# A feed-forward's activation sums in SBUF: whole rows of 448 columns, or token block by token block

## The diff under test

The axes of `tz` are put in another order: the token block comes first, and within a block lie the three sums, the two parts, the four 128-row chunks and 112 tokens. Its size stays. The matmuls of j = 2, 4, 5 read it as four runs of 112 columns, 10,752 bytes apart in a partition; ScalarE and VectorE write it in the same four runs.

```diff
-        tz = sb("tz", [P, 3, 2, KH, BW], F32R)
+        tz = sb("tz", [P, BT, 3, 2, KH, TS], F32R)
...
         def moving(j, u, c):
             if j in (2, 4, 5):
-                return tz[:, (None, None, 1, None, 0, 2)[j], u, c, :]
+                return tz[:, :, (None, None, 1, None, 0, 2)[j], u, c, :]
             t, k = ((0, 0), (0, 1), None, (1, 0), None, None, (1, 1))[j]
             return zh[:, t * BT:(t + 1) * BT, u, k * KH + c, :]
...
         def t_place(i, u, c):
-            return quadrant(1, u, c) if i == T3 else four(tz[:, i, u, c, :])
+            return quadrant(1, u, c) if i == T3 else tz[:, :, i, u, c, :]
```

## What the kernel has to compute

```python
x = x + xattn(layernorm(x), ctx_2048, mask)        # 8 x 224 tokens, D = 1024
h0 = layernorm(x)
h = rmsnorm(h0, ln2_w)
gate_pre = h @ W_in_base.T + mod * (h @ A) @ B     # mod from a self-attention, rank 16
gate = silu(gate_pre)                              # F = 4096
up = h @ W_up_base.T
out = x + h0 + (gate * up) @ W_down.T
```

## The kernel as it stood

| | |
|---|---|
| time, median of 3 | 2709.93 us (2709.82 to 2719.52) |
| the profiled execution's own time | 2723.59 us |
| its span | 2721.8 us |
| TensorE matmul busy | 2630.0 us, 97% |
| TensorE weight load busy | 2324.9 us, 85% |
| VectorE busy | 1809.6 us, 66% |
| ScalarE busy | 1050.0 us, 39% |
| chain that ended last, on TensorE | 63% of the span |
| of it, line 1234 (the seven products) | 40% |
| of it, line 1256 (down projection) | 22% |

### Its profile

How to read it: one execution, slowest core, us unless ns; L and a number is a source line. 1 busy time by engine, 2 the same in 40 slices (tenths; PEclk the granted TensorE clock), 3 DMA queues, 4 the chain that set the end, 5 groups by cost and what they waited for, 6 DMA issues and landing times.

```text
span 2721.8 us, 41863 instructions
## 1 busy us (share of the span) xinstructions
PE 2630.0 (97%) x13464; PEld 2324.9 (85%) x13464; DVE 1809.6 (66%) x3464; ACT 1050.0 (39%) x2037; POOL 665.3 (24%) x479
## 2 busy tenths in 40 slices
PE   6999997999999999999999999998999999999999
PEld 3888886898989888888888888887888888888887
DVE  4877764777767666656665666577666666666656
ACT  3556553666656532322232223223232223222321
POOL 0011102100000043232323232323333332323231
PEclk8999998999999899999999999999999999999999
DMA  7877769000000031121112111244112111211122
GB/s 246 252 237 244 234 219 317 31 23 25 24 25 23 10 125 67 48 70 55 63 47 70 58 60 47 70 151 164 63 56 70 48 62 55 70 48 63 54 70 78
DMA packets 90798, 254.53 MB, mean 94 GB/s; under 512 B 9334, under 2 KB 33878, under 8 KB 90686
## 3 DMA queue, kind: packets, MB, share of 16 engines
q1 hardware_dynamic: 85054, 227.44, 25.3%
q0 software_dynamic: 5632, 25.69, 2.7%
HBM read 218.98 MB, written 34.12 MB: 93 GB/s over the span
## 4 chain that ended last, share of the span: by engine, by line
PE 63%; DVE 1%; DMA 1%; issue 1%; ACT 0%; POOL 0%; SPq 0%; DVEq 0%; ACTq 0%
PE ps_d L1256 22%; PE ps_z L1234 10%; PE ps_y L1234 10%; PE ps_w L1234 10%; PE ps_x L1234 10%; DMA z_first<-zT_dram 1%; PE ps_w L1242 0%; PE ps_y L1242 0%; DMA w_raw<-in_w_in 0%; DVE w L1409 0%; DVE wd L1413 0%; PE ps_z L1212 0%; DMA wd_raw<-in_w_down 0%; PE ps_y L1212 0%; PE ps_x L1212 0%
## 5 line engine op out<-in xcount | busy, mean ns | idle before, releaser
L1256 PE MATMUL ps_d<-wd,hid 128*128 128x512 f32 x2688 | 619.3, 391 | 2.6 <-issue 2.6
L1256 PEld LDWEIGHTS ps_d<-wd,hid 128*128 128x128 f32 x2688 | 506.6, 189 | 108.4 <-issue 3.0
L1174 POOL TENSOR_TENSOR w_raw<-w_raw,ln 128x1024 f32<-128x1024 f32 x128 | 241.6, 1909 | 859.3 <-DMA w_raw<-in_w_up 516.2
L1452 DVE TENSOR_TENSOR out_acc<-ps_d,out_acc 128x512 f32<-128x512 f32 x448 | 308.6, 689 | 167.6 <-PE ps_d L1256 163.7
L1315 ACT ACTIVATE wd<-wd_raw 128x1024 fp32r<-128x1024 f32 x64 | 67.9, 1061 | 575.6 <-PE ps_d L1256 467.8
L1409 DVE TENSOR_TENSOR w<-w_raw,w 128x512 fp32r<-128x512 f32 x257 | 201.3, 784 | 16.5 <-ACT w L1310 16.5
L1310 ACT ACTIVATE w<-w_raw 128x512 fp32r<-128x512 f32 x257 | 157.0, 623 | 116.1 <-POOL w_raw L1174 90.6
L1328 ACT ACTIVATE gate<-gate 128x448 f32<-128x448 f32 x128 | 74.0, 578 | 268.6 <-DVE gate L1421 268.6
L686 POOL TENSOR_TENSOR w_raw<-w_raw,s_tmp 128x512 f32<-128x512 f32 x65 | 87.1, 1339 | 305.3 <-DVE w L1409 304.7
L431 PE MATMUL ps_s<-z_first 128*112 128x376 f32 x768 | 142.7, 342 | 5.6 <-DVE low L589 3.1
L461 PE MATMUL ps_r<-z_last,pT 128*112 128x512 f32 (+1 forms) x576 | 143.7, 409 | 1.8 <-DVE pT L575 1.8
(11 more groups left out here) (236 smaller groups left out, 5078.7 us busy)
## 6 DMA issues: line engine op xcount, KB each, us to landing
w_raw<-in_w_in SPq DMA_DIRECT2D x66, 512.0 KB, 4.2
w_raw<-in_w_up SPq DMA_DIRECT2D x64, 512.0 KB, 4.2
wd_raw<-in_w_down SPq DMA_DIRECT2D x64, 512.0 KB, 5.1
ctT_raw<-in_ctxT SPq DMA_DIRECT2D x64, 375.0 KB, 7.6
ctx_raw<-in_ctx SPq DMA_DIRECT2D x40, 512.0 KB, 8.0
zT_dram<-z_last POOLq DMA_DIRECT2D x16, 896.0 KB, 5.4
z_first<-zT_dram SPq DMA_DIRECT2D x16, 896.0 KB, 12.2
xa<-in_x SPq DMA_DIRECT2D x16, 448.0 KB, 8.4
```

The costliest lines, as they stand in the source:

```text
L1174: nc.gpsimd.tensor_tensor(raw[:, i], raw[:, i], keep["ln2"][:].unsqueeze(2).to_broadcast([P, DC, P]), ALU.mult).then_inc(weights.scaled, 1)
L1256: last = nc.tensor.matmul(ps_d[(2 * k + at) % 4][:], hid[:, g, u, j * P:(j + 1) * P], wd[:, g, v, h * 512:(h + 1) * 512], start=(g == 0 an ...
L1452: nc.vector.tensor_tensor(part, ps_d[(2 * k + at) % 4][:], part, ALU.add).then_inc(added, 1)
```

## Measured

New time over old: 0.9978, so close to no change.

| | before | after |
|---|---|---|
| time, median | 2711.48 us (22 runs) | 2705.74 us (22 runs) |
| lowest to highest | 2703.84 to 2719.52 us | 2697.51 to 2712.07 us |
| span of the profiled execution | 2721.8 us | 2708.6 us |

The ratio is 0.9978, with a 95% interval of 0.9969 to 0.9987: 3.5 to 8.4 us less. The gain is small and clear of the noise, though single runs of the two kernels overlap widely.

The account below looks back on a forecast made before the run. TensorE, nearly always busy in the feed-forward, was taken as the bound; 192 tz products at 0.03 us less gave 2709.9 - 5.8 = 2704 us. It predicted 2704.5 us, range 2701 to 2711.5.

Parts of the forecast that it names:

- That TensorE sets the pace: Feed-forward: TensorE busy 819.80 of 820 and 825.15 of 830 us, so start-to-start changes enter the end time one for one.
- That the kernel before already showed both forms side by side: Feed-forward products: z_first read in four runs of 112 takes 2.44 to 2.45 us, tz in one run 2.47 us.
- that the sums would fall to the distance of the other operand: Feed-forward: all 192 tz products fall to the distance of z_first, about 0.03 us less each.
- That it would be the form of the read and not where `tz` lies, its weights or the order of the products: tz products: run form gives the gain; nearest rival, place, weights or order, leaves 2710 us; no chance of its own given.
- The size of the term: tz matmuls, 2304 or 192 products of 12: 192 x 0.03 = 5.8 us less, 2 to 3 ns a matmul.
- the sum of the prediction: Whole kernel: the tz products' 5.8 us off 2709.9 us, giving 2704 us.
- That nothing is owed to the writes of `tz`: Writes of tz: a few dozen instructions on two engines that are not the limit, already in a four-block view; given nothing.
- The fear that far jumps cost something: tz reads: three farther jumps might cost 3 ns a matmul, 6.9 us on top, 2717 us; no chance of its own.

## Looking back

### Why the prediction was right, and where a term was off

**That TensorE sets the pace, so that its distances go into the time one for one: right.** It was busy 819.8 and 819.9 of 820 us in a long stretch of the feed-forward before and after, and did 3878 matmuls in that window in place of 3862. A step of the feed-forward loop fell from 54.30 to 54.06 us.

**That the kernel before already showed both forms side by side, and that the sums would fall to the distance of the other operand: right.** The products that read `z_first` in four runs took 2.44 to 2.45 us, those that read `tz` in one run 2.47 to 2.48 us. After the change all take 2.44 to 2.45 us, and the distances of single matmuls of `tz` follow those of `z_first` position by position. One comparison in the kernel before was sharper than the prediction used: the operand of j = 3 is also a sum, written by ScalarE and VectorE like the others, but in the place of a quarter of `z_first` (`t_place` puts it there). Read in four runs, its products took 203.8 ns a matmul already before, so that nothing there speaks for a price of being a sum.

**That it would be the form of the read and not where `tz` lies, its weights or the order of the products: left open in the prediction, now shown for this kernel.** This is the main cause of the measured 5.7 us (ratio 0.9978, 0.9969 to 0.9987): a float32 matmul of 448 columns whose moving operand is one run started the next one 206.5 ns later on the mean of a step, and in four runs 203.5 ns later. With weights and order unchanged, and the sums kept in their old bytes and only the blocks within them parted, a step took 54.06 us and the ratio was 0.9982 (0.9970 to 0.9994). With nearly every operand moved but each still one run, a step took 54.30 us and the ratio was 1.0006 (0.9993 to 1.0020). Not parted from the form was the distance between the starts of consecutive chunks' operands, 448 bytes in both layouts of four runs and 1,792 or more in those of one run.

**The size of the term: right for the matmuls it counted, but somewhat small.** The prediction took 0.03 us a product from a few starts printed to 0.01 us, and so 192 x 0.03 = 5.8 us. The starts of all steps give 0.036 us a `tz` product, or 3.0 ns a matmul, at the upper end of its "2 to 3 ns", and 192 x 0.036 = 6.9 us. The means of both forms in the trace of before, 206.5 and 203.5 ns, would have given the same. Another 0.023 us a step, 0.7 us in all, came off the matmuls around the `tz` products, which the prediction did not count. Together a step is 0.24 us shorter, and 32 x 0.24 = 7.7 us. The measured difference of the medians, 5.7 us, lies by the sum of the prediction, but its interval of 3.5 to 8.4 us holds both numbers. The agreement to a tenth is luck. The predicted time, 2704.5 us against 2705.74 us measured, is lower in part because it started from 2709.9 us, the median of three runs, where 22 runs gave 2711.48 us.

**That nothing is owed to the writes of `tz`: right.** ScalarE's copies from PSUM took 544 to 546 ns in the median before and 544 to 545 ns after, VectorE's subtractions 624 to 625 ns and 625 ns.

**The fear that far jumps cost something: unfounded.** Blocks 1,792 and 10,752 bytes apart gave the same step of 54.06 us. The Trainium skill, "Advanced Engine Details and Errata", SBUF Cachelines, says that accesses that change their 16-byte line each time pay, and those that hit a line at least twice do not. The runs agree as far as they reach: a run of 112 float32 is 28 such lines, read to the end before the jump, and three jumps brought no loss in any layout at 448 or 512 columns.

**What the prediction would have had wrong as a rule.** It spoke as if a single run held the engine longer as such. For 448 columns that is what happens, and the sum needed no more. As a rule it is false: at 512 columns, one run and four runs took 227 ns each, and breaking up the operand of all 2688 matmuls of the down projection moved nothing (54.30 us a step as before; ratio 1.0012, 0.9992 to 1.0032). At 384 columns one run was the cheaper form by 2 to 4 ns, and at 416 and 480 columns by about 1 ns, in a kernel where products of different widths followed one another. Nor does every further break save something: two runs of 224 kept all but 0.01 us of the step's gain, while eight runs of 56 lost nearly half of it (54.17 us).

Why the single run of 448 falls into a slower beat stays open. Its distances are 206 or 207 ns at nearly every position, while those of four runs go from 198 to 210 ns in a pattern that repeats. Eight runs took about 205.6 ns in one half of the step and 203.5 ns in the other. This looks like two rhythms of the engine falling in or out of step with one another, which is an argument from the look of the numbers and not something that a run here isolated.

### What to carry to other kernels

Where TensorE never waits, read the start-to-start distance of its matmuls in the profile, and compare groups of equal shape that differ in one respect: here a difference of 1.5% between them (206.5 and 203.5 ns) was real and could be had. Take the forecast from the mean of many starts, and not from two. In these runs it depended on the column count whether a moving operand was better in one run or in several, so measure the pair at the count that the kernel has. To judge a change of this size, compare the period of a steady loop, which repeats to 0.01 us, and not the time of a few runs.

### What the runs showed of the hardware that was not expected

Distances between starts at the full granted clock (1.00 in the stretch from 1000 to 1820 us), of float32 operands each with a weight load of its own, do not grow evenly with the columns: 173, 188.7, 206.7, 217 and 226.7 ns for one run of 384, 416, 448, 480 and 512. From 416 to 448 they grow by 18 ns, from 480 to 512 by 10 ns.

The Trainium skill, "TensorE: Matmul & The Clock Gate", Back-to-back issue gap, gives the isolated gap of a warm matmul as the columns over 2.4 GHz plus 2.5 ns. By it, an estimate for 448 columns is 189 ns; the traces here, with fp32r operands and a weight load before every matmul, show 203 to 207 ns. For 512 columns the estimate is 216 ns and the traces show 227 ns. The measured distances are what a forecast for such a kernel should start from.

The first nine matmuls of the down projection, behind products of 448 columns, took 224 to 236 ns each and only then 227 ns steadily, in the kernel before and after alike. So here too the distance depends on what ran just before.
